# Feed-forward and routing of a transformer layer: groups of four batches, or a pipeline over pairs

### Which function is being tuned?

```python
h = _layernorm(x) * (1 + ca) + sa
x = x + ga * attn_ref(h, ...)        # attention, then z = relu(rms_norm(y) @ W1) @ W2; returns z + y
h = _layernorm(x) * (1 + cb) + sb    # the part that the kernel calls H2
x = x + gb * ffn_ref(h, ...)
# ffn_ref:
scores = sigmoid(h @ gate_w.T)
_, topk_ids = top_k(scores + e_bias, 4)
topk_w = take_along_axis(scores, topk_ids) ; topk_w = topk_w / sum(topk_w)
# every expert: silu(h @ w1) * (h @ w3) * weight, times w2, summed
```

### What does the change do?

- Feed-forward and routing go in turns over pairs of batches. In a turn one pair (`ms`) passes feed-forward, statistics and layernorm, the pair before it (`rs`) is chosen and placed, and the next pair (`nxt`) has its first batch staged. The work of both is interleaved on every engine in a fixed order.
- The layernorm's scaling moves from VectorE (`tensor_scalar`) to ScalarE (`Identity` with scale and bias); VectorE computes -mean x deviation for it. The copy of `place_no` moves to ScalarE too.
- The one-hots `OH` are bf16 and doubled. The mask (a reduction over the 4 choices) and `seen` are gone: TensorE adds the one-hots of the 4 choices into a running sum in PSUM bank 6, first with the strict triangle `tri`, and later with its complement `rest`, 24 small products a batch instead of 5.
- In attention TensorE does `products` 0 ahead of `qk_T`, and `products` 1 ahead of `ctx_T`; ScalarE's `context` waits for `o2_done`.

```diff
+        def all_turns(eng, turn):
+            pairs = [pair_of(2 * k, 2 * (k % 2)) for k in range(NPAIR)] + [[]]
+            turn(pairs[0], [], pairs[1], 0)
...
+            turn([], pairs[-2], [], NPAIR)
# ScalarE
+            def normal(b, n, k):
+                act.wait_ge(s["ln_ready"], k + 1)
+                act.wait_ge(s["h2_free"], b + 1)
+                for t in range(TPB):
+                    c_ = (n % 2) * TPB + t
+                    last = act.activation(H2[n][:, t, :], tok1(X, b, t), ACT.Identity, bias=nmr_g[:, c_:c_ + 1],
+                                          scale=rstd_g[:, c_:c_ + 1])
+                last.then_inc(s["xn_ready"], 1)
...
+            def turn(ms, rs, nxt, k):
+                if ms:
+                    relu(*ms[0])
+                if rs:
+                    routed(*rs[1])
+                if ms:
+                    stage(*ms[1])
+                    m_evac(*ms[1])
+                    if nxt:
+                        stage(*nxt[0])
+                    relu(*ms[1])
+                    normal(*ms[0], k)
+                    normal(*ms[1], k)
+                    if nxt:
+                        m_evac(*nxt[0])
+                    routed(*ms[0])
# TensorE, attention
+                products(b, par, 0, b + 3 if left >= 2 else NB)
                 if left >= 1:
                     qk_T(b + 1, b + 3 if left >= 2 else NB)
-                products(b, par, 0, b + 3 if left >= 2 else NB)
                 pair(b, par, 2)
 
+                products(b, par, 1)
                 if not first:
                     ctx_T(b - 1, b + 2 if left >= 1 else NB)
-                products(b, par, 1)
# TensorE, routing
+            def count(at, left, right, start=False):
+                for k in range(TOPK):
+                    last = pe.matmul(bank(6, NE, at * NE), left[:, :], right[:, k, :], start=start and k == 0, stop=True,
+                                     skip_group_check=True)
+                return last
+            def all_before(n):
+                count(0, rest, OH[n % 2][:, 0, :, :])
+                return count(0, onesb, OH[n % 2][:, 1, :, :])
+            def ranks(b, n):
+                pe.wait_ge(s["r_mask"], b + 1)
+                if not at(b, 0):
+                    all_before(n + 1)
+                    count(1, rest, OH[(n + 1) % 2][:, 1, :, :])
+                count(0, tri, OH[n % 2][:, 0, :, :], start=at(b, 0))
+                count(1, onesb, OH[n % 2][:, 0, :, :])
+                count(1, tri, OH[n % 2][:, 1, :, :]).then_inc(s["r_rank"], 1)
+            def turn(ms, rs, nxt, k):
                 if rs:
+                    logits(*rs[1])
                 if ms:
+                    mlp_out(*ms[0])
+                    m_transposes(*ms[1])
+                if rs:
+                    ranks(*rs[0])
+                if ms:
+                    hidden(*ms[1])
+                    if nxt:
+                        m_transposes(*nxt[0])
+                    mlp_out(*ms[1])
+                if rs:
+                    ranks(*rs[1])
+                if nxt:
+                    hidden(*nxt[0])
+                if ms:
+                    logits(*ms[0])
# VectorE
-            def group(ms, rs, n):
...
+            def turn(ms, rs, nxt, k):
+                if rs:
+                    pick(*rs[0])
                 if ms:
+                    mlp_out(*ms[0], 0)
+                if rs:
+                    place(*rs[0])
+                if ms:
+                    mlp_out(*ms[1], 1)
+                    group_stats(k, 2 * TPB)
+                if rs:
+                    pick(*rs[1])
+                if ms:
+                    modulated(*ms[0])
+                if rs:
+                    place(*rs[1])
+                if ms:
+                    modulated(*ms[1])
```

More of the change, by code:

```diff
@@ L49 @@
 GROUP = 4
-LEAD = ([0], [1], [2, 3])
+NPAIR = NB // 2
 S_A, S_B = 0, 2
@@ L92, in build @@
         tri = sb("tri", [P, P], BF16)
+        rest = sb("rest", [P, P], BF16)
         onesb = sb("onesb", [P, P], BF16)
@@ L175, in build @@
         H2T = [PR[i][:, SEQ:2 * SEQ] for i in range(2)]
-        th = sb("th", [P, TPB, NE])
+        th = [sb(f"th{i}", [P, TPB, NE]) for i in range(2)]
         score = sb("score", [P, TPB, NE])
@@ L180, in build @@
         topi = sb("topi", [P, TPB, 8], U32)
-        OH = sb("OH", [P, TPB, TOPK, NE])
+        OH = [sb(f"OH{i}", [P, TPB, TOPK, NE], BF16) for i in range(2)]
         OHT = sb("OHT", [P, TPB, TOPK, NE])
-        maskb = sb("maskb", [P, TPB, NE], BF16)
-        seen = sb("seen", [P, NE], BF16)
         rank = sb("rank", [P, TPB, NE])
@@ L190, in build @@
         rstd_g = sb("rstd_g", [P, GROUP * TPB])
+        nmr_g = sb("nmr_g", [P, GROUP * TPB])
         var_g = sb("var_g", [P, GROUP * TPB])
@@ L233, in build @@
             c_s ys_staged m_t m_tev m_hid relu_act w1_scaled m_z z_done
-            m_s h_s rt_s rg_s h2_free h2_ready r_t r_tev r_lg r_th r_mask r_rank  pos_ready
+            m_s h_s rt_s rg_s h2_free h2_ready r_t r_tev r_lg r_th r_mask r_rank ln_ready xn_ready  pos_ready
              cnt_pe zero_ready zero_done  x_rows0 x_rows1 x_rows2 x_rows3  tv_pe tv_ready rows_ready t_ready
@@ L247, in bank, with pair_of @@
             return PS[:, b, m:m + n]
[L249 to L255, removed]
+        def pair_of(b, n):
+            return [(b, n), (b + 1, n + 1)]
+        def all_turns(eng, turn):
+            pairs = [pair_of(2 * k, 2 * (k % 2)) for k in range(NPAIR)] + [[]]
+            turn(pairs[0], [], pairs[1], 0)
+            turn(pairs[1], pairs[0], pairs[2], 1)
+            turn(pairs[2], pairs[1], pairs[3], 2)
+            with eng.Fori(0, NPAIR // 2 - 2) as four:
+                b = four * 4
+                turn(pair_of(b + 6, 2), pair_of(b + 4, 0), pair_of(b + 8, 0), four * 2 + 3)
+                turn(pair_of(b + 8, 0), pair_of(b + 6, 2), pair_of(b + 10, 2), four * 2 + 4)
+            turn(pairs[-2], pairs[-3], [], NPAIR - 1)
+            turn([], pairs[-2], [], NPAIR)
         def settle(eng):
@@ L433, in _ @@
             st(pool.memset(tri[:, :], 1.0))
+            st(pool.memset(rest[:, :], 1.0))
             st.wait()
@@ L439, in _ @@
                                pattern=[[1, P]], channel_multiplier=-1)
+            pool.affine_select(out=rest[:, :], in_=rest[:, :], compare_op=ALU.is_ge, fill=0.0, base=0,
+                               pattern=[[-1, P]], channel_multiplier=1)
             pool.memset(onesb[:, :], 1.0)
@@ L442, in _ @@
             pool.memset(onesf[:, :], 1.0)
-            pool.memset(seen[:, :], 0.0)
             pool.iota(iota_e[:, :], [[1, NE]], base=0, channel_multiplier=0, allow_small_or_imprecise_dtypes=True)
@@ L659, in context @@
                 act.wait_ge(s["pv_done"], b * 4 + 2 * half + 2 + 2)
+                if half == 0 and not at(b, 0):
+                    act.wait_ge(s["o2_done"], b)
                 v = bank(CTX + half).rearrange("p (g t) -> p g t", t=SEQ)
@@ L705, in _ @@
             yn_T(NB - 1)
[L708 to L738, removed]
@@ L739, in _, with stage @@
-            act.wait_ge(s["o2_done"], NB)
[L740 to L747, removed]
+            def stage(b, n):
+                act.wait_ge(s["y_ready"], b + 1)
+                if not at(b, 0, 1):
+                    act.wait_ge(s["z_done"], b)
+                act.activation(YS[n % 2], tok(Y, b, 0, TPB), ACT.Copy).then_inc(s["ys_staged"], 1)
@@ new lines, in m_evac, with relu @@
+            def m_evac(b, n):
+                act.wait_ge(s["m_t"], b + 1)
+                act.activation(mT[n % 2], bank(0, SEQ), ACT.Copy).then_inc(s["m_tev"], 1)
+            def relu(b, n):
+                act.wait_ge(s["m_hid"], b + 1)
+                act.activation(hid[n % 2][:, :, :].rearrange("p (a c) t -> p a (c t)", a=2), PS[:, 1:3, :],
+                               ACT.Relu).then_inc(s["relu_act"], 1)
+            def normal(b, n, k):
[6 more added lines that the diff above has]
+                last.then_inc(s["xn_ready"], 1)
@@ new lines, in routed @@
+            def routed(b, n):
+                act.wait_ge(s["r_t"], b + 1)
+                act.activation(H2T[n % 2], bank(4, SEQ), ACT.Copy).then_inc(s["r_tev"], 1)
+                act.wait_ge(s["r_lg"], b + 1)
+                act.activation(th[n % 2][:, :, :].rearrange("p t e -> p (t e)"), bank(5, TPB * NE),
+                               ACT.Tanh, scale=0.5).then_inc(s["r_th"], 1)
+                act.activation(ROWS[n][:, :, 1:TOPK, 0:D], H2[n].unsqueeze(2).to_broadcast([P, TPB, TOPK - 1, D]),
+                               ACT.Copy)
+                act.activation(ROWS[n][:, :, :, D + 1], place_no[:, bass.ds(b * TPB * TOPK, TPB * TOPK)]
+                               .rearrange("p (t k) -> p t k", t=TPB), ACT.Copy).then_inc(s["h2_copies"], 1)
@@ L749, in silu @@
+            act.wait_ge(s["o2_done"], NB)
+            stage(0, 0)
+            m_evac(0, 0)
+            all_turns(act, turn)
             def silu(i, par):
@@ L948, in _ @@
```

(114 more changed lines are left out.)

### What did one profiled run look like?

One profiled execution on the slowest core, in us unless ns is written; L12 is line 12 of the kernel. 1 busy time (PEld: TensorE's weight loads), 2 busy tenths in 40 slices (PEclk: granted clock), 3 DMA queues, 4 the chain that ended last, 5 costly groups with the idle time before them and its releaser, 6 DMA issues.

```text
span 922.7 us, 15600 instructions
## 1 busy us (share of the span) xinstructions
PE 508.8 (55%) x4121; PEld 401.0 (43%) x4122; DVE 454.2 (49%) x1314; ACT 263.2 (29%) x531; POOL 427.8 (46%) x647
## 2 busy tenths in 40 slices
PE   2255888888876556445353420056646476766345
PEld 0133555555554444344242310055645466756234
DVE  4544888878775556437545663023223233323216
ACT  0124777777775212112121210011111111111100
POOL 3453665666530033605436557205565655565620
PEclk9867999999999767758666555577778877788669
DMA  5464000000501300101101111333323232222066
GB/s 159 148 186 92 2 0 0 0 0 0 184 2 53 89 26 26 50 2 40 35 29 51 39 42 58 118 80 87 88 80 91 68 83 82 76 78 62 9 239 217
DMA packets 66095, 63.90 MB, mean 69 GB/s; under 512 B 10189, under 2 KB 57536, under 8 KB 66048
## 3 DMA queue, kind: packets, MB, share of 16 engines
q1 hardware_dynamic: 46016, 40.10, 14.6%
q0 software_dynamic: 9216, 17.86, 5.8%
q10 hardware_dynamic: 10816, 5.38, 2.1%
HBM read 40.86 MB, written 27.67 MB: 74 GB/s over the span
## 4 chain that ended last, share of the span: by engine, by line
PE 27%; issue 24%; DVE 16%; another core or an unknown queue 14%; SPq 8%; ACT 4%; DMA 4%; DVEq 1%; ACTq 1%
PE PS L1045 4%; DVE L L1257 4%; PE PS L844 3%; PE PS L969 3%; PE PS L867 2%; SPq L369 2%; PE PS L985 2%; SPq L357 2%; PE PS L819 2%; DMA out<-V 2%; PE PS L883 2%; SPq L310 2%; PE PS L1063 1%; DMA w2e<-in_w 1%
## 5 line engine op out<-in xcount | busy, mean ns | idle before, releaser
L591 POOL DMA_INDIRECT xs<-QKT,posi x128 | 124.4, 972 | 188.4 <-issue 96.2
L1257 DVE TENSOR_TENSOR L<-PS,BIAS 128x768 f32<-128x768 f32 x128 | 116.6, 952 | 47.7 <-PE PS L847 43.3
L1045 PE MATMUL PS<-BIAS,V 128*128 x320 | 80.7, 408 | 95.4 <-DVE V L1550 50.7
L656 ACT ACTIVATE PR<-L 128x768 f32<-128x768 f32 x128 | 106.0, 842 | 77.7 <-DVE L L1257 77.2
L608 POOL DMA_INDIRECT ys<-hid,yidx x80 | 78.7, 983 | 86.0 <-DVE yidx L1567 62.1
L1045 PEld LDWEIGHTS PS<-BIAS,V 128*128 128x128 f32 x320 | 66.4, 237 | 102.1 <-issue 102.1
L608 POOL DMA_INDIRECT ys<-YT,yidx x80 | 78.6, 983 | 56.7 <-DVE yidx L1567 35.3
L752 ACT ACTIVATE L<-PS 128x384 f32<-128x384 f32 x40 | 19.6, 491 | 179.5 <-remote 71.6
L969 PE MATMUL PS<-YT,w1s 128*128 128x256 f32 x128 | 45.3, 515 | 33.5 <-ACT YT L718 33.4
L844 PE MATMUL PS<-QKT 32*128 32x256 f32 x512 | 47.8, 443 | 27.9 <-DVE L L1257 27.0
L985 PE MATMUL PS<-w2s,hid 128*128 128x128 f32 x256 | 44.1, 343 | 23.1 <-ACT hid L731 19.3
(11 more groups left out here) (238 smaller groups left out, 1143.7 us busy)
## 6 DMA issues: line engine op xcount, KB each, us to landing
PR<-xs SPq DMA_DIRECT2D x160, 72.0 KB
BIAS<-ys SPq DMA_DIRECT2D x12, 512.0 KB, 8.7
modb<-mod_rows SPq DMA_DIRECT2D x1, 4096.0 KB, 13.0
dist_rep<-dist_row SPq DMA_DIRECT2D x4, 768.0 KB
X<-in_x ACTq DMA_DIRECT2D x4, 512.0 KB, 7.1
BIAS<-dist_rep SPq DMA_DIRECT2D x16, 128.0 KB, 2.4
xs<-QKT,posi POOLq DMA_INDIRECT x128
w2e<-ys SPq DMA_DIRECT2D x4, 512.0 KB, 11.0
```

Source lines behind the costliest of these rows:

```text
L591: pool.indirect_dma_start(out=xs, out_offset=bass.IndirectOffsetOnAxis(ap=posi[j][:, t * TOPK + k:t * TOPK + k + 1], axis=0), in_=ROWS[j][ ...
L656: act.activation(PR[u % 4][:, :], L[u % 2][:, :], ACT.Exp).then_inc(s["exp_done"], 1)
L1045: last = pe.matmul(bank(2 + 2 * par + j // 2, 2 * INNER, (j % 2) * 2 * INNER), xgT[par][:, j * P:(j + 1) * P], w13[:, bass.ds(e * (2 * INN ...
L1257: return dve.tensor_tensor(L[u % 2][:, :].rearrange("p (j w) -> p j w", j=2), PS[:, at:at + 2, 0:HW], BIAS[:, u, :].rearrange("p (j w) -> ...
```

### How long did it take before?

| what | value |
|---|---|
| time, median of 3 runs | 922.11 us (915.88 to 924.99) |
| the profiled execution | 924.56 us, span 922.7 us |
| TensorE busy | 508.8 us (55%) |
| VectorE busy | 454.2 us (49%) |
| ScalarE busy | 263.2 us (29%) |
| GpSimd busy | 427.8 us (46%) |
| positions `posi` written (VectorE, L1482), first and last start | 327.4 and 565.8 us |
| indirect stores of L591 (GpSimd) | 128, 124.4 us busy |

### Faster or slower?

Faster: a run takes 3.2% less time than it did.

The kernel after takes 892.38 us (median of 10 runs, 885.58 to 898.23) against 922.01 us: the ratio is 0.9682, 95% interval 0.9643 to 0.9722, so about 29 us less. The profiled execution has a span of 893.4 us against 922.7 us.

What follows compares the result with a forecast made beforehand. GpSimd's indirect stores, waiting for positions, were taken to bound routing, with a new turn held by the second batch's wait for stores. 922 less 35 (routing) less 7 (attention) gave 880 us, range 856 to 906.

Steps and rivals of the forecast that it cites:

- the stores are too short of work: Routing on GpSimd: 128 indirect stores need 161 us back to back but run from 328.60 to 582.13 us, about 92 us more.
- the holes in them: Each group of four batches starts with a hole of 13 to 31 us in GpSimd's stores, with shorter ones later.
- attention's 7 us: In attention, products ahead of transposes fill part of TensorE's 12.0 us of waiting for ScalarE, counted as 7 us.
- the feed-forward waits for row buffers which the stores hold: Feed-forward beside routing: it waits for buffers the stores still hold, so the next group's first rows come late.
- the wait of 16.42 us: A stretch of the chain in the kernel before, read as the feed-forward waiting for buffers held by stores.
- ScalarE's normalizing of the second batch waits for the first routed batch's stores: In the new turn it waits until 8 stores (10.1 us) are out; some 17 us more of work follow.
- 27.5 us a pair against 31: Feed-forward and routing turn: estimated 27.5 us a pair against 31, above GpSimd's floor of 20.2 us.
- The routing's gain of 35 us: Seven turns of 27.5 us and a short last one put the last placing near 531 us instead of 565.8.
- The lighter VectorE: In feed-forward and routing, VectorE loses a reduce, two adds, a copy and two normalizing operations; no separate gain was given.
- The first placing: Start of routing: the first placing comes near 333 us, a little later than in the kernel before.

### Why was the prediction right in its number and wrong in a part of its reasons?

The kernel became 29 us faster, inside the forecast range of 856 to 906 us, but less than the 42 us of the forecast. By the marks of the two traces the 29.3 us are 7.5 us in attention, 10.7 us given back on the way to the first placing, and 32.5 us won from the first placing to the last; what follows is equal within 2 us.

The main cause is that the indirect stores cost the new turns less. Shown by exchange: with two plain stores a batch of the same bytes (placing by expert left out) the kernel before takes 853.0 us and the kernel after 856.43 us, so the indirect stores cost the one 69 us and the other 36 us, and without them the change gains nothing. From the first to the last positions they cost the kernel before 55 us (238.3 against 183.1) and the kernel after 21 (205.8 against 185.0), 34 us less, which makes up the whole of the 32.5 us won there; behind the last positions they cost 16 us (40.9 against 24.8) and 14 us. The traces show how: while GpSimd issues a run of them, TensorE's results reach VectorE and ScalarE late. The kernel before has runs of 16 stores and five waits of 8 to 16 us of ScalarE, 58.2 us in all; the kernel after mostly has runs of 8, and its waits of this kind, of either engine, are at most 5.4 us. That the shorter runs make the difference isn't shown by itself: with groups of two in the kernel before the runs stay at 16 stores, and ScalarE's waits of this kind are 23.9 us.

Where the gain lies is another matter. It is at the start of the routing: the fifth placing came 93.7 us after the first before and 59.7 us after. With the grouping alone changed to pairs in the kernel before it is 56.7 us, so the pairs made this part; and with plain stores 23.1 us of the 34.1 us stay (76.9 against 53.8 us). In the steady part, from the fifth to the thirteenth placing, the two kernels are equal with indirect stores (119.1 and 117.9 us), but with plain ones the new turns are 19.0 us slower (106.5 against 87.5). The change removes waits for the stores there and puts a longer cycle of its own in their place.

The order of one turn of the kernel after shows which wait was forecast wrongly. VectorE ends the statistics (`nmr_g`), ScalarE at once normalizes both batches (four operations, x4), and the last of the eight stores of the first routed batch is issued only then:

```profile
457.94 0.16 DVE L1440 SCALAR_TENSOR_TENSOR nmr_g<-mean_g,rstd_g 128x4 f32<-128x4 f32 x1
458.24 1.65 ACT L741 ACTIVATE QKT<-X,nmr_g,rstd_g 128x128 f32 x4 [8.22 <-issue]
458.37 0.96 POOL L602 DMA_INDIRECT xs<-QKT,posi  x1 [0.30 <-issue]
```

Point by point:

- **That the stores are too short of work, and that the holes in them are the gain: right.** GpSimd's wait for positions fell from 91.9 to 62.1 us, its busy time stayed at 124.4 us, and the last positions came 29.4 us earlier (565.8 to 536.4). The forecast, with attention's 7 us counted on top of its 35 us, had 42 us there.
- **That the feed-forward waits for row buffers which the stores hold, and that the wait of 16.42 us is one of these: wrong.** In the kernel before, the operation that waits for a buffer (VectorE's normalizing, L1413) was idle for 1.6 us in all ahead of it. The 16.42 us were a wait for TensorE's transposes, done 13 us earlier by their records. With plain stores these waits are gone. That the stores hold the feed-forward back was right; the way in which they do was not.
- **That in the new turn ScalarE's normalizing of the second batch waits for the first routed batch's stores, which gives 27.5 us a turn: the failed step.** It never did. In all eight turns ScalarE does the normalizing of both batches in one go, starting within 0.15 us of the end of VectorE's last statistics operation, and in six of them while GpSimd still issues that batch's stores. ScalarE sat 65.4 us in all ahead of these operations (for 17.0 us of them the profile names `nmr_g` as the releaser, for the rest none), and still 62.7 us with plain stores, all of it for `nmr_g`. What held a turn were two other things. One is the cycle of second feed-forward, statistics, choice, rank products and next hidden layer: moving that hidden layer ahead of the rank products, and ScalarE's part of it ahead of the normalizing, took the kernel from 892 to 876 us, and a steady turn from 29.5 to 28.0 us. The other is the late results during the stores: with plain stores the turn is 26.6 us.
- **The size of a turn, 27.5 us a pair against 31: mis-sized, and the gain expected in the wrong place.** The forecast had some 3.5 us won in each of seven turns. Between the fifth and the thirteenth placing the kernel after needs 29.5 us a pair, the kernel before 29.8. The routing's gain of 35 us measured 21.8 us (32.5 less the 10.7 given back) and came from the start.
- **Attention, 7 us: right.** With TensorE's old order put back in attention the kernel took 898.37 us, about 4.5 us more, though the intervals overlap, and the first hidden layer came 5.8 us later; between the kernels before and after it is 7.5 us.
- **The lighter VectorE counted for little.** With the mask's reduction, the adds and the copy put back, some 18 us of work, the time rose by about 3.5 us, and by no more than some 10 us within the intervals.
- **The first placing: right in direction, too small.** It was forecast 5.6 us later (333 against 327.4) ahead of attention's gain. From the first hidden layer on it came 10.7 us later (37.0 us instead of 26.3); attention's gain brings it to 330.6 us.

That the time fell inside the range is in part luck: the turn didn't shorten as forecast, and the gain at the start, which the forecast hadn't singled out, stood in for it.

What stays open is why TensorE's results come late. The plain stores use the same kind of queue and move the same 17.9 MB in all with the experts' stores, but occupy GpSimd for 24.2 us and not 124.4, with 32 instructions and not 128. Whether it is GpSimd's occupation, the smaller transfers or their scattered places wasn't tried. Nor is it told apart for certain whether the products themselves ended late or only their signals. One row speaks for the signals: the hidden layer right behind the wait (445.23 us) took 3.78 us at a granted clock of 0.50 and not 1.99 us, as after other stretches in which TensorE sat idle.

### What carries over to other kernels?

When an engine stays idle although its only releaser has long ended by the trace, look at what else runs until the wait ends: here it was a row of indirect stores. Exchange such a suspect for a cheap one in both kernels that are compared; here that showed that the gain of a reordering was a gain against the stores. Then compare stretch by stretch and not only the totals: the equal totals with plain stores hid a start that was 23.1 us shorter and a steady part that was 19.0 us longer. In a pipeline with fixed order on each engine, work that is ready should stand ahead of the operation that waits, above all on TensorE, whose next products here ran at the lower clock after the idle time (3.76 us for a hidden layer instead of 1.99).

### What did the runs show of the hardware that was not expected?

- While 16 indirect stores from GpSimd ran back to back (1.26 us each), results of TensorE were seen up to 13 us after the recorded end of the products, by VectorE and ScalarE at the same moment (444.80 and 444.87 us), 2.3 us after the last store had been issued. With plain stores this didn't occur. The Trainium skill ("SBUF — State Buffer", the section "SBUF: two separate sides") says that within the engine side only the port pair of VectorE and GpSimd contends, and that TensorE and ScalarE never wait on anyone. That rule is on access to SBUF. No row here shows a port, so the traces neither bear it out nor go against it; they show only that ScalarE went on 13.2 us after the recorded end of TensorE's transposes, and that such waits went away with the indirect stores.
- An indirect store of 128 rows of 576 bytes takes GpSimd 0.96 us (1.26 us from one to the next); a plain store of four times the bytes takes it 0.76 us.
